# Two score matmuls ahead instead of one in the attention loop of a two-layer kernel

## Chip, cores and metric

The kernel runs on 8 cores of one Trainium2 chip. Each core computes one of the 8 batch rows on its own (2048 tokens of width 1024); the cores exchange nothing. The time is the device time of the slowest core in microseconds (us).

## The reference

Two layers, each a token mixer and a feed-forward block, each followed by an addition of the input and a layer norm. The change lies in the first mixer, causal attention with 16 heads of width 64 and a distance penalty:

```python
q, k, v = (heads(Wq), heads(Wk), heads(Wv))
scores = jnp.einsum('bhqd,bhkd->bhqk', q, k)
pos = jnp.arange(n)
dist = jnp.abs(pos[None, :] - pos[:, None]).astype(scores.dtype)
scores = scores - slopes[:, None, None] * dist
causal = pos[None, :] > pos[:, None]
scores = jnp.where(causal, -jnp.inf, scores)
attn = jax.nn.softmax(scores / math.sqrt(HD), axis=-1)
ctx = jnp.einsum('bhqk,bhkd->bhqd', attn, v)
ctx = ctx.transpose(0, 2, 1, 3).reshape(b, n, d)
return ctx @ Wo + bo
```

The rest (a gated feed-forward block on the top half of the tokens, a recurrent mixer with exponential decay, a second gated feed-forward block) is left as it is by the change.

## The kernel before

All data stay transposed: channels on the partitions, tokens along the free dimension, as eight tiles `XR` (float32) and `XB` (bf16). The stages follow one another with barriers between them: attention (`l0_attn`), layer norm, feed-forward (`l0_ffn`, its loops in `ffn_core`), layer norm, the recurrent mixer (`l1_attn`), layer norm, feed-forward (`l1_ffn`), layer norm. In both feed-forward blocks L788 multiplies by the first weight matrix, L811 and L829 by the second.

`l0_attn` first computes the values of all heads into one tile `VT`, in which each head has 64 columns and a column of ones. Then it goes through 8 pairs of heads. For each pair it loads the weights of queries and keys (L405, L408), multiplies (L435: eight matmuls for 512 tokens) and evicts to `QA` and `KA`, one buffer per head of the pair (L444, L449). Four more rows of `QA` and `KA` carry the distance penalty, so a score matmul contracts over 68 rows.

For each of the two heads it runs four query tiles of 512 queries. Tile `qt` sees `4*qt + 4` blocks of 128 keys, one key step each: 4, 8, 12 and 16 steps, 40 a head, 640 in all. A step consists of

- L467, on TensorE (PE): the score matmul, 128 keys by 512 queries, into one of three PSUM banks `Psc`;
- L476, on ScalarE (ACT): the exponential from PSUM into one of three bf16 tiles `PBt`;
- L484, on VectorE (DVE), in the last four steps of a tile only: the product with a causal mask of zeros and ones;
- L495, on PE: the context matmul, which adds values times `PBt` into the tile's own bank `pcx` (65 rows, the last of them the sum of the exponentials).

L467, L476 and L484 are issued by `emit_S`, L495 by `emit_ctx`. Each engine executes its instructions in the order of these calls; each instruction waits by semaphores for what it reads and for the last users of what it overwrites. So the order of the calls sets the order of the matmuls on PE. It is written out by hand in a small loop:

```python
                    emit_S(kts[0])
                    for idx in range(len(kts)):
                        if idx + 1 < len(kts):
                            emit_S(kts[idx + 1])
                        emit_ctx(idx)
```

After a tile L510 and L517 evict the sums and the context. After the four tiles of a head the sums are inverted on ACT (L526, L529), broadcast on PE (L539) and multiplied into the context (L545). After all heads comes the output projection (L569).

Of the kernel before, what the change touches and what calls it, by code (L numbers as in the profile page):

```python
# [139 lines left out]
class Build:  # L140
# [189 lines left out]
    def l0_attn(self):  # L330
# [72 lines left out]
        def prefetch_w(hp):  # L403
            wqb, wkb = WQB[0], WKB[0]
            tq = em.dma("gpsimd", lambda e, p=hp, b=wqb: e.dma_start(  # L405
                out=b.ap[:], in_=wq[p]), after=wqb.wdeps())
            wqb.wrote(tq)
            tk = em.dma("gpsimd", lambda e, p=hp, b=wkb: e.dma_start(  # L408
                out=b.ap[:], in_=wk[p]), after=wkb.wdeps())
            wkb.wrote(tk)  # L410
# [12 lines left out]
        for hp in range(H // 2):  # L423
            qa2 = [QA[0], QA[1]]
            ka2 = [KA[0], KA[1]]
            wqb, wkb = WQB[0], WKB[0]
            prefetch_w(hp)
            prefetch_bufs(hp, 0)
            prefetch_bufs(hp, 1)
            for (bufs, wbuf, Ps) in ((qa2, wqb, Pq), (ka2, wkb, Pk)):  # L430
                for tt in range(NTT):
                    col = tt * 512
                    mm = None
                    for kc in range(NC):
                        mm = em.op("tensor", lambda e, k=kc, w=wbuf, P=Ps, c=col: e.matmul(  # L435
                            P.ap[:], w.ap[:, k * 128:(k + 1) * 128],
                            self.XB[k].ap[:, c:c + 512],
                            start=(k == 0), stop=(k == NC - 1)),
                            after=(wbuf.rdeps() + self.XB[kc].rdeps() +
                                   (Ps.wdeps() if kc == 0 else [])))  # L440
                        wbuf.read(mm)
                        self.XB[kc].read(mm)
                    Ps.wrote(mm)
                    ev0 = em.op("vector", lambda e, P=Ps, b=bufs[0], c=col: e.tensor_copy(  # L444
                        b.ap[0:64, c:c + 512], P.ap[0:64, :]),
                        after=Ps.rdeps() + bufs[0].wdeps())
                    Ps.read(ev0)
                    bufs[0].wrote(ev0)
                    ev1 = em.op("vector", lambda e, P=Ps, b=bufs[1], c=col: e.tensor_copy(  # L449
                        b.ap[0:64, c:c + 512], P.ap[64:128, :]),  # L450
                        after=Ps.rdeps() + bufs[1].wdeps())
                    Ps.read(ev1)
                    bufs[1].wrote(ev1)
            for i in range(2):
                h = 2 * hp + i
                qa, ka = qa2[i], ka2[i]
                for qt in range(NTT):
                    qcol = qt * 512
                    pcx = Pcx[qt % 2]
                    kts = list(range(0, min(4 * qt + 4, 16)))  # L460
                    pend = []
                    def emit_S(kt):
                        psc = Psc[pbi[0] % 3]
                        pb = PB[pbi[0] % 3]
                        pbi[0] += 1
                        tmm = em.op("tensor", lambda e, P=psc, k=kt, q=qcol,
                                    kb=ka, qb=qa: e.matmul(  # L467
                            P.ap[:], kb.ap[0:68, k * 128:(k + 1) * 128],
                            qb.ap[0:68, q:q + 512], start=True, stop=True),
                            after=ka.rdeps() + qa.rdeps() + psc.wdeps())  # L470
                        ka.read(tmm)
                        qa.read(tmm)
                        psc.wrote(tmm)
                        dv = 4 * qt - kt
                        bcol = h * 19 + (dv + 3)
                        tex = em.op("scalar", lambda e, P=psc, b=pb, bc=bcol: e.activation(  # L476
                            b.ap[:], P.ap[:], AF.Exp, scale=0.125,
                            bias=BSP.ap[:, bc:bc + 1]),
                            after=psc.rdeps() + pb.wdeps() + BSP.rdeps())
                        psc.read(tex)  # L480
                        pb.wrote(tex)
                        j = kt - 4 * qt
                        if j >= 0:
                            tmk = em.op("vector", lambda e, b=pb, jj=j: e.tensor_tensor(  # L484
                                b.ap[:], b.ap[:], M01.ap[:, jj * 512:(jj + 1) * 512],
                                ALU.mult), after=pb.wdeps() + M01.rdeps())
                            M01.read(tmk)
                            pb.wrote(tmk)
                        pend.append((kt, pb))
                    def emit_ctx(idx):  # L490
                        kt, pb = pend[idx]
                        first = (idx == 0)
                        last = (idx == len(kts) - 1)
                        tcx = em.op("tensor", lambda e, P=pcx, b=pb, k=kt, hh=h,
                                    f=first, l=last: e.matmul(  # L495
                            P.ap[0:65, :],
                            VT.ap[:, (k * H + hh) * 65:(k * H + hh) * 65 + 65],
                            b.ap[:], start=f, stop=l),
                            after=pb.rdeps() + VT.rdeps() + (pcx.wdeps() if first else []))
                        pb.read(tcx)  # L500
                        VT.read(tcx)
                        if last:
                            pcx.wrote(tcx)
                    emit_S(kts[0])
                    for idx in range(len(kts)):
                        if idx + 1 < len(kts):
                            emit_S(kts[idx + 1])
                        emit_ctx(idx)
                    denr = DENR[0]
                    td = em.op("vector", lambda e, P=pcx, d=denr, q=qcol: e.tensor_copy(  # L510
                        d.ap[0:1, q:q + 512], P.ap[64:65, :]),
                        after=pcx.rdeps() + denr.wdeps())
                    pcx.read(td)
                    denr.wrote(td)
                    cc = h // 2
                    rbase = (h % 2) * 64
                    te = em.op("vector", lambda e, P=pcx, ch=cc, rb=rbase, q=qcol: e.tensor_copy(  # L517
                        CTX[ch].ap[rb:rb + 64, q:q + 512], P.ap[0:64, :]),
                        after=pcx.rdeps() + CTX[cc].wdeps())
                    pcx.read(te)  # L520
                    CTX[cc].wrote(te)
                    norm_jobs.append((h, qt, hp % 2))
                if True:
                    denr = DENR[0]
                    rbr = RBR[0]
                    tl = em.op("scalar", lambda e, d=denr: e.activation(  # L526
                        d.ap[:], d.ap[:], AF.Ln), after=denr.wdeps())
                    denr.wrote(tl)
                    tx = em.op("scalar", lambda e, d=denr, r=rbr: e.activation(  # L529
                        r.ap[:], d.ap[:], AF.Exp, scale=-1.0),  # L530
                        after=[tl] + rbr.wdeps())
                    denr.read(tx)
                    rbr.wrote(tx)
                    cc = h // 2
                    rbase = (h % 2) * 64
                    for qt in range(NTT):
                        qcol = qt * 512
                        pbc = Pbc2[qt % 2]
                        tbc = em.op("tensor", lambda e, r=rbr, P=pbc, q=qcol: e.matmul(  # L539
                            P.ap[:], self.OB1.ap[:], r.ap[0:1, q:q + 512],  # L540
                            start=True, stop=True),
                            after=[tx] + pbc.wdeps())
                        rbr.read(tbc)
                        pbc.wrote(tbc)
                        tn = em.op("vector", lambda e, ch=cc, rb=rbase, q=qcol, P=pbc: e.tensor_tensor(  # L545
                            CTX[ch].ap[rb:rb + 64, q:q + 512],
                            CTX[ch].ap[rb:rb + 64, q:q + 512], P.ap[0:64, :],
                            ALU.mult), after=CTX[cc].wdeps() + pbc.rdeps() + [tbc])
                        pbc.read(tn)
                        CTX[cc].wrote(tn)  # L550
# [813 lines left out]
```

How the kernel before makes its waits and increments, by code:

```python
            def body(e, _eng=eng_name):  # L103
                for (eng, waits, fn, inc) in self.q:
                    if eng != _eng:
                        continue
                    for (sem, v) in waits:
                        e.wait_ge(sem, v)
                    if fn is None:
                        continue
                    instr = fn(e)
                    if inc is not None:
                        instr.then_inc(*inc)
```

## Time and profile before

| | |
|---|---|
| median of 2 runs | 3834.72 us (3790.3 to 3879.13) |
| the profiled execution | 3790.01 us |
| its span on the slowest core (core 1) | 3788.4 us |
| PE busy with matmuls | 2355.2 us, 62% of the span |
| PE weight loads | 814.7 us, 22% |
| DVE | 1245.8 us, 33% |
| ACT | 968.9 us, 26% |
| POOL | 598.4 us, 16% |
| mean granted clock of TensorE | 0.714 |

Busy times are sums over stages that follow one another and are bound by different engines, so no engine's share over the whole span says what bounds a stage. A matmul's duration in the trace covers its way through the array; matmuls overlap, so the distance from one start to the next (the pitch) says more than the duration. The granted clock is 1.00 at 2.4 GHz and 0.50 at 1.2 GHz.

### The profile page before, as it was taken

Reading aid. Unit: us, or ns where it says so; the run is one execution under the profiler, and the core shown is the slowest. Engines: PE = TensorE matmul, PEld = TensorE weight load, DVE = VectorE, ACT = ScalarE, POOL = GpSimd, SP = SyncE. Lnnn points to the kernel's source line nnn. Section 1 sums busy time; section 2 is a strip of 40 time slices with the busy share of each in tenths; the row PEclk is TensorE's granted clock in tenths of the full one; section 3 lists DMA queues with packets and bytes.
Section 4 is the critical chain, followed back from the end, with each engine's and each line's share of the span. In section 5 each row is a group of like instructions: output and inputs, shape, how many; then the busy total and the mean of one; then the engine's idle time right before and its main releaser. Section 6 shows DMA issues by size and latency. Waiting matters only on the chain.

```text
span 3788.4 us, 28744 instructions; the slowest of 8 cores (3771.2 to 3788.4 us)
## 1 busy us (share of the span) xinstructions
PE 2355.2 (62%) x7902; PEld 814.7 (22%) x7902; DVE 1245.8 (33%) x1905; ACT 968.9 (26%) x1369; POOL 598.4 (16%) x592
## 2 busy tenths in 40 slices
PE   3676676676676753487696841555843386786941
PEld 1211111111111210133242300222310132332410
DVE  1223223223323255300001047877656310101045
ACT  0053353353353311111020111434431011110211
POOL 0000000000000024000000026655335000000014
PEclk9856656656656675698898955777965598897955
DMA  6100000000000000399898932411100389898932
GB/s 152 23 1 6 6 1 6 6 1 7 6 1 1 12 12 14 54 154 167 148 171 147 157 55 45 74 39 40 56 14 0 56 153 163 150 167 153 159 67 89
DMA packets 48327, 259.02 MB, mean 68 GB/s; under 512 B 4721, under 2 KB 13234, under 8 KB 20658
## 3 DMA queue, kind: packets, MB, share of 16 engines
q0 software_dynamic: 32256, 222.35, 34.9%
q1 hardware_dynamic: 15794, 34.58, 2.7%
q8 instruction: 74, 1.21, 0.1%
q14 instruction: 75, 0.61, 0.1%
q10 hardware_dynamic: 128, 0.26, 0.0%
HBM read 471.07 MB, written 12.60 MB: 128 GB/s over the span
## 4 chain that ended last, share of the span: by engine, by line
PE 45%; DVE 18%; DMA 15%; issue 8%; ACT 7%; POOL 5%; another core or an unknown queue 2%; DVEq 1%; ACTq 0%; POOLq 0%; SPq 0%
PE P L788 10%; PE P L495 7%; PE P L811 7%; PE P L467 6%; PE P L435 4%; DMA W2B<-W2g 4%; ACT PBt L476 3%; DMA X2B<-W2g 3%; DMA W1B<-W1g 3%; DMA X1B<-W1g 3%; PE P L829 2%; PE P L1099 2%; PE P L371 2%; PE P L569 2%
## 5 line engine op out<-in xcount | busy, mean ns | idle before, releaser
L476 ACT ACTIVATE PBt<-P,BSP 128x512 bf16<-128x512 f32 x640 | 432.3, 687 | 580.1 <-PE P L467 571.9
L495 PE MATMUL P<-PBt,VT 128*65 128x512 bf16 x640 | 387.0, 605 | 158.1 <-DVE PBt L484 110.4
L796 ACT ACTIVATE HB<-P,CP 128x512 bf16<-128x512 f32 x256 | 176.0, 687 | 967.0 <-PE P L788 957.8
L467 PE MATMUL P<-QA,KA 68*128 68x512 bf16 x640 | 385.4, 622 | 8.0 <-DVE KA L444 8.0
L484 DVE TENSOR_TENSOR PBt<-PBt,M 128x512 bf16<-128x512 bf16 x256 | 108.7, 425 | 524.7 <-ACT PBt L476 524.4
L788 PE MATMUL P<-XB,X1B 128*128 128x512 bf16 x1024 | 249.5, 389 | 14.7 <-DMA X1B<-W1g 13.9
L788 PE MATMUL P<-XB,W1B 128*128 128x512 bf16 x1024 | 248.3, 388 | 16.0 <-DMA W1B<-W1g 14.9
L754 DVE SCALAR_TENSOR_TENSOR F0T<-P,CP,GBF 128x512 f32<-128x512 f32 x32 | 23.9, 746 | 589.1 <-PE P L811 401.1
L495 PEld LDWEIGHTS P<-PBt,VT 128*65 128x65 bf16 x640 | 83.3, 130 | 583.0 <-issue 583.0
L1187 DVE SCALAR_TENSOR_TENSOR F1T<-P,CP,XR 128x512 f32<-128x512 f32 x32 | 23.9, 747 | 561.3 <-PE P L811 395.0
L811 PE MATMUL P<-HB,W2B 128*128 128x512 bf16 x768 | 185.3, 379 | 0.2 <-DMA W2B<-W2g 0.2
L811 PE MATMUL P<-HB,X2B 128*128 128x512 bf16 x768 | 185.3, 379 | 0.0
L829 PE MATMUL P<-HB,W2B 128*128 128x512 bf16 x256 | 98.9, 554 | 122.0 <-DMA W2B<-W2g 120.5
L829 PE MATMUL P<-HB,X2B 128*128 128x512 bf16 x256 | 100.6, 562 | 117.3 <-DMA X2B<-W2g 115.3
L245 PE MATMUL P<-XB,OC 128*1 128x512 bf16 x128 | 72.1, 563 | 160.3 <-DVE XB L321 97.2
L1011 PE MATMUL P<-XB,KTA 128*128 128x512 bf16 x256 | 77.1, 450 | 150.4 <-ACT EKb L1018 96.7
L405 POOL DMA_DIRECT2D WQB<-Wqh x8 | 4.2, 528 | 832.0 <-PE P L435 790.0
L788 PEld LDWEIGHTS P<-XB,X1B 128*128 128x128 bf16 x1024 | 101.0, 100 | 147.0 <-issue 36.4
L788 PEld LDWEIGHTS P<-XB,W1B 128*128 128x128 bf16 x1024 | 100.6, 99 | 148.4 <-issue 37.7
L435 PE MATMUL P<-XB,WQB 128*128 128x512 bf16 x256 | 85.4, 494 | 48.3 <-DVE QA L449 41.5
L371 PE MATMUL P<-WVbf,XB 128*128 128x512 bf16 x256 | 60.2, 400 | 74.7 <-DMA WVbf<-Wvh 74.7
L1099 PE MATMUL P<-RWK,OTB 128*128 128x512 bf16 x256 | 66.5, 425 | 49.4 <-DMA OTB<-ot_bf 25.1
(259 smaller groups left out, 3037.9 us busy)
## 6 DMA issues: line engine op xcount, KB each, us to landing
W2B<-W2g POOLq DMA_DIRECT2D x64, 1024.0 KB, 10.8
X2B<-W2g POOLq DMA_DIRECT2D x64, 1024.0 KB, 10.7
W1B<-W1g POOLq DMA_DIRECT2D x32, 1024.0 KB, 12.7
X1B<-W1g POOLq DMA_DIRECT2D x32, 1024.0 KB, 12.9
XR<-xT SPq DMA_DIRECT2D x8, 1024.0 KB
RTA<-rt_bf SPq DMA_DIRECT2D x32, 256.0 KB
OTB<-ot_bf SPq DMA_DIRECT2D x8, 1024.0 KB
yT<-XR SPq DMA_DIRECT2D x8, 1024.0 KB
```

What stands on the lines that cost most here:

```text
L371: mt = em.op("tensor", lambda e, k=kc, ti=tile, P=Pv: e.matmul(P.ap[:], self.XB[k].ap[:, ti * 128:(ti + 1) * 128], WV.ap[:, k * 512:(k + 1 ...
L435: mm = em.op("tensor", lambda e, k=kc, w=wbuf, P=Ps, c=col: e.matmul(P.ap[:], w.ap[:, k * 128:(k + 1) * 128], self.XB[k].ap[:, c:c + 512], ...
L467: kb=ka, qb=qa: e.matmul(P.ap[:], kb.ap[0:68, k * 128:(k + 1) * 128], qb.ap[0:68, q:q + 512], start=True, stop=True),
L476: tex = em.op("scalar", lambda e, P=psc, b=pb, bc=bcol: e.activation(b.ap[:], P.ap[:], AF.Exp, scale=0.125, bias=BSP.ap[:, bc:bc + 1]), af ...
L484: tmk = em.op("vector", lambda e, b=pb, jj=j: e.tensor_tensor(b.ap[:], b.ap[:], M01.ap[:, jj * 512:(jj + 1) * 512], ALU.mult), after=pb.wd ...
L495: f=first, l=last: e.matmul(P.ap[0:65, :], VT.ap[:, (k * H + hh) * 65:(k * H + hh) * 65 + 65], b.ap[:], start=f, stop=l),
L788: mm = em.op("tensor", lambda e, k=kc, q=hq, P=Ph, b=w1b, c=col: e.matmul(P.ap[:], b.ap[:, q * 1024 + k * 128: q * 1024 + k * 128 + 128], ...
L796: ev = em.op("scalar", lambda e, P=Ph, h=hc: e.activation(HBc[h].ap, P.ap[:], act, bias=self.CP.ap[:, b1_off + h:b1_off + h + 1], scale=1. ...
L811: mm = em.op("tensor", lambda e, q=hq, o=oc, b=w2b, h=hc, Pp=P: e.matmul(Pp.ap[:], b.ap[:, q * 1024 + o * 128: q * 1024 + o * 128 + 128], ...
L829: mm = em.op("tensor", lambda e, q=hq, o=oc, b=w2b, h=hc, Pp=P: e.matmul(Pp.ap[:], b.ap[:, q * 1024 + o * 128: q * 1024 + o * 128 + 128], ...
L1011: mm = em.op("tensor", lambda e, k=kc, w=wb, P=Pp, xi=xin, o=off: e.matmul(P.ap[:], w.ap[:, o + k * 128: o + k * 128 + 128], xi[k].ap[:], ...
L1099: mm = em.op("tensor", lambda e, c=cc, o=oi, Pp=Po, r=rwk: e.matmul(Pp.ap[:], OTB.ap[:, c * 512 + o * 128: c * 512 + o * 128 + 128], r.ap[ ...
```

## The change

`emit_S` is called for two steps before the loop, and in the loop for the step two ahead.

```diff
                     emit_S(kts[0])
+                    if len(kts) > 1:
+                        emit_S(kts[1])
                     for idx in range(len(kts)):
-                        if idx + 1 < len(kts):
-                            emit_S(kts[idx + 1])
+                        if idx + 2 < len(kts):
+                            emit_S(kts[idx + 2])
                         emit_ctx(idx)
```

The order of the instructions on PE, at the start of the second query tile of the first head (8 key steps). `P0`, `P1`, `P5` are the three score banks, `P3` the context bank of this tile; S_scalar, S_vector and S_tensor are the semaphores that ACT, DVE and PE count up. Before:

```order
L467 MATMUL P1<-QA0,KA0 128x512 [waits S_tensor,S_scalar]
L467 MATMUL P5<-QA0,KA0 128x512 [waits S_tensor,S_scalar]
L495 MATMUL P3<-PBt1,VT 65x512 [waits S_scalar]
L467 MATMUL P0<-QA0,KA0 128x512 [waits S_tensor]
L495 MATMUL P3<-PBt2,VT 65x512 [waits S_scalar]
L467 MATMUL P1<-QA0,KA0 128x512 [waits S_tensor]
L495 MATMUL P3<-PBt0,VT 65x512 [waits S_scalar]
```

The same place on PE in the changed kernel:

```order
L467 MATMUL P1<-QA0,KA0 128x512 [waits S_tensor,S_scalar]
L467 MATMUL P5<-QA0,KA0 128x512 [waits S_tensor,S_scalar]
L467 MATMUL P0<-QA0,KA0 128x512 [waits S_tensor,S_scalar]
L495 MATMUL P3<-PBt1,VT 65x512 [waits S_scalar]
L467 MATMUL P1<-QA0,KA0 128x512 [waits S_tensor]
L495 MATMUL P3<-PBt2,VT 65x512 [waits S_scalar]
L467 MATMUL P5<-QA0,KA0 128x512 [waits S_tensor]
L495 MATMUL P3<-PBt0,VT 65x512 [waits S_scalar]
```

Three score matmuls, one for each bank, now stand ahead of the first context matmul, and from there on a context matmul has two later score matmuls ahead of it where it had one.

The end of the same tile on PE, its last four steps being the masked ones (their context matmuls wait for S_vector). Before:

```order
L467 MATMUL P0<-QA0,KA0 128x512 [waits S_tensor]
L495 MATMUL P3<-PBt2,VT 65x512 [waits S_vector]
L467 MATMUL P1<-QA0,KA0 128x512 [waits S_tensor]
L495 MATMUL P3<-PBt0,VT 65x512 [waits S_vector]
L467 MATMUL P5<-QA0,KA0 128x512 [waits S_tensor,S_scalar]
L495 MATMUL P3<-PBt1,VT 65x512 [waits S_vector]
L495 MATMUL P3<-PBt2,VT 65x512 [waits S_vector]
L467 MATMUL P0<-QA0,KA0 128x512 [waits S_tensor,S_scalar]
```

The same place on PE in the changed kernel:

```order
L467 MATMUL P1<-QA0,KA0 128x512 [waits S_tensor]
L495 MATMUL P3<-PBt2,VT 65x512 [waits S_vector]
L467 MATMUL P5<-QA0,KA0 128x512 [waits S_tensor,S_scalar]
L495 MATMUL P3<-PBt0,VT 65x512 [waits S_vector]
L495 MATMUL P3<-PBt1,VT 65x512 [waits S_vector]
L495 MATMUL P3<-PBt2,VT 65x512 [waits S_vector]
L467 MATMUL P0<-QA0,KA0 128x512 [waits S_tensor,S_scalar]
```

A tile now ends with three context matmuls in a row where it ended with two; the next tile's first score matmul still stands behind the last of them. The number of matmuls of either kind is the same. ACT, DVE, POOL and SP keep their order. Score matmuls that wait for both S_tensor and S_scalar are 160 before and 208 after.

## Rows read from the trace of the kernel before

**Rows 1.** Page, costliest groups: | busy us, mean ns | idle us before <-releaser.

```profile
L476 ACT ACTIVATE PBt<-P,BSP 128x512 bf16<-128x512 f32 x640 | 432.3, 687 | 580.1 <-PE P L467 571.9
L495 PE MATMUL P<-PBt,VT 128*65 128x512 bf16 x640 | 387.0, 605 | 158.1 <-DVE PBt L484 110.4
L467 PE MATMUL P<-QA,KA 68*128 68x512 bf16 x640 | 385.4, 622 | 8.0 <-DVE KA L444 8.0
L484 DVE TENSOR_TENSOR PBt<-PBt,M 128x512 bf16<-128x512 bf16 x256 | 108.7, 425 | 524.7 <-ACT PBt L476 524.4
```

**Rows 2.** Windows: length, PE, PEld, DVE, ACT, POOL busy, PEclk, DMA, GB/s.

```profile
229.90:235.80 5.90, 3.96 (x9) 0.93 (x9) 2.97 (x6) 2.64 (x4) 0.00 (x0) 0.50 0.00 1
235.80:245.80 10.00, 7.74 (x17) 1.91 (x16) 3.07 (x6) 5.39 (x8) 0.00 (x0) 0.50 0.00 0
245.80:260.10 14.30, 11.51 (x25) 2.90 (x24) 3.07 (x6) 8.03 (x12) 0.00 (x0) 0.50 0.00 1
260.10:278.40 18.30, 15.51 (x33) 3.67 (x31) 3.07 (x6) 10.89 (x16) 0.00 (x0) 0.50 0.00 1
278.40:286.30 7.90, 2.13 (x5) 0.36 (x6) 3.25 (x5) 3.82 (x2) 0.00 (x0) 0.50 0.01 4
286.30:316.10 29.80, 16.77 (x65) 5.96 (x64) 11.21 (x18) 0.00 (x0) 0.92 (x2) 0.93 0.07 9
...
286.20:1280.00 993.80, 689.64 (x1620) 178.78 (x1619) 283.63 (x500) 428.02 (x586) 6.33 (x12) 0.59 0.03 4
...
1610.00:1700.00 90.00, 78.05 (x352) 34.16 (x350) 8.21 (x12) 15.81 (x23) 6.85 (x13) 0.96 0.92 152
```

**Rows 3.** Timeline, unmasked steps of one tile: start us, us, engine, line, operation [idle before].

```profile
204.57 1.27 ACT L476 ACTIVATE PBt<-P,BSP 128x512 bf16<-128x512 f32 x2 [1.86 <-PE P L467]
...
205.81 0.63 PE L467 MATMUL P<-QA,KA 68*128 68x512 bf16 x1
...
206.24 0.63 PE L495 MATMUL P<-PBt,VT 128*65 128x512 bf16 x1
...
206.59 0.69 ACT L476 ACTIVATE PBt<-P,BSP 128x512 bf16<-128x512 f32 x1 [0.75 <-PE P L467]
206.66 0.63 PE L467 MATMUL P<-QA,KA 68*128 68x512 bf16 x1
...
207.42 0.61 PE L495 MATMUL P<-PBt,VT 128*65 128x512 bf16 x1
207.44 0.69 ACT L476 ACTIVATE PBt<-P,BSP 128x512 bf16<-128x512 f32 x1 [0.17 <-PE P L467]
...
209.44 0.61 PE L495 MATMUL P<-PBt,VT 128*65 128x512 bf16 x1
```

**Rows 4.** Timeline, masked steps at the end of the same tile.

```profile
216.69 0.69 ACT L476 ACTIVATE PBt<-P,BSP 128x512 bf16<-128x512 f32 x1 [0.48 <-PE P L467]
...
217.48 0.42 DVE L484 TENSOR_TENSOR PBt<-PBt,M 128x512 bf16<-128x512 bf16 x1 [11.91 <-ACT PBt L476]
...
218.05 0.61 PE L495 MATMUL P<-PBt,VT 128*65 128x512 bf16 x1 [0.66 <-DVE PBt L484]
...
220.60 0.61 PE L495 MATMUL P<-PBt,VT 128*65 128x512 bf16 x1 [0.66 <-DVE PBt L484]
```

**Rows 5.** Timeline: a step at 2.4 GHz, and two groups of a later projection.

```profile
176.56 0.38 PE L467 MATMUL P<-QA,KA 68*128 68x512 bf16 x1
...
177.04 1.33 ACT L476 ACTIVATE PBt<-P,BSP 128x512 bf16<-128x512 f32 x2 [0.79 <-PE P L467]
...
286.27 3.59 PE L435 MATMUL P<-XB,WQB 128*128 128x512 bf16 x8
291.59 1.89 PE L435 MATMUL P<-XB,WQB 128*128 128x512 bf16 x8 [1.73 <-DVE QA L449]
```

**Rows 6.** The page's costliest groups: matmuls of the feed-forward stages.

```profile
L788 PE MATMUL P<-XB,X1B 128*128 128x512 bf16 x1024 | 249.5, 389 | 14.7 <-DMA X1B<-W1g 13.9
...
L811 PE MATMUL P<-HB,X2B 128*128 128x512 bf16 x768 | 185.3, 379 | 0.0
```

## Prediction

> **What bounds the kernel now.** I read the page's costliest groups first, to see which engine the attention loop waits on. In the loop L467 is the score matmul (S below), L476 the exponential, L484 the mask product, L495 the context matmul (C). ACT is busy 432 us there and idle 580 us ahead of L476, nearly all of it waiting for S; the reader is to see that the engine with the necessary work is the one that waits [rows 1]. Then the windows by stage, over one head (229.9 to 286.3 us, query tiles of 4, 8, 12 and 16 key steps): the tiles take 5.9, 10.0, 14.3 and 18.3 us, and 7.9 us go to normalisation, so 56.4 us a head. The granted clock is 0.50, the 1.2 GHz level, in every one of these stretches, and 0.59 over the attention as a whole only because the projections between heads (29.8 us, clock 0.93) run mostly at 2.4 GHz [rows 2].
>
> Then the timeline of one unmasked stretch, step by step [rows 3]. S starts at 205.81, its exp at 206.59 (0.78 us later), its C at 207.42 (0.83 us after the exp's start), the C two steps on at 209.44. So two steps take 2.02 us. The reason is the order on PE: the S for step k+2 stands behind C of step k, so S, exp, C form a loop: pitch from C to the next S 0.42, then 0.78, then 0.83, together 2.03 us, and the loop carries two steps. Within it PE streams four matmuls, from 205.81 to 206.66 two of them in 0.85 us, so 0.425 each, 1.70 of 2.02 us, 84% filled. Neither PE (0.85 us a step) nor ACT (two exps queued together take 1.27 us where one takes 0.69, so 0.58 us a step) is the limit at 1.01 us a step; the loop is.
>
> A masked step has the mask product in the loop [rows 4]: exp starts at 216.69, mask at 217.48, C at 218.05, 1.36 us after the exp. The loop is 0.42 + 0.78 + 1.36 = 2.56 us for two steps, and the next such C is indeed at 220.60, 2.55 us on: 1.28 us a step. A head has 40 steps; the last four of each tile are masked, 16, so 24 are not.
>
> **What the change does to the loop.** It moves every S but the first of a tile ahead of one more C. No instruction is added or removed: 640 S, 640 exps, 640 C, 256 masks [rows 1], no DMA moved, no other queue passed. S of step k+3 now stands behind C of step k, so the loop carries three steps. The three P banks and three PBt buffers just allow it: S of step k+2 reuses the bank that exp k-1 read, and C k-1, which waited for that exp, stands ahead of it in PE's order. Its new second wait, on ACT, appears in 48 more places; bounds are nothing and one matmul pitch at 2.4 GHz, 0.22 us (below), 10 us in all; I take nothing, since the exp is long done and another matmul is streaming.
>
> At 1.2 GHz, unmasked: the loop gives 2.03 / 3 = 0.68 us a step, two matmuls on PE need 0.85. So PE becomes the limit, with no gaps: 0.85 instead of 1.01, 0.16 saved. Masked: 2.56 / 3 = 0.85, the same as PE: 0.43 saved. The last step of each tile gains nothing, because its C waits for its own exp and mask in either order, so 12 masked steps count: 24 x 0.16 + 12 x 0.43 = 9.0 us a head.
>
> At 2.4 GHz the pieces are shorter: S to exp 0.48 (176.56 to 177.04), eight projection matmuls 1.89 us against 3.59, so a pitch of (1.89 - 0.38) / 7 = 0.216 [rows 5]. Unmasked the loop is 0.22 + 0.48 + 0.83 = 1.53, a third of it 0.51; PE needs 0.43; ACT needs 0.58 and is the limit: 0.43 saved. That ACT pitch comes from one pair; the nearest bound above is a whole exp, 0.69, which would give 0.32. I take 0.58, since in that pair ACT really had two scores ready. Masked: (0.22 + 0.48 + 1.36) / 3 = 0.69, 0.59 saved. Sum 24 x 0.43 + 12 x 0.59 = 17.4 us a head (14.8 with the longer exp pitch).
>
> The Trainium skill, "ScalarE: Activation LUTs", section "What ACT_TABLE_LOAD costs", puts an activation with a pointer bias at about 280 ns plus 0.833 ns a column and lets neighbours overlap by about 93 ns; my estimate from that page for 512 columns is 614 ns. The pair in the rows shows 583, and by the page the forecast would come out some 9 us later.
>
> At a tile's start C of step 0 now stands behind three S. It waits anyway 0.78 + 0.83 = 1.61 us at 1.2 GHz, three pitches are 1.28; this cover is enough, and without it the cost would be one pitch, 0.43 x 64 tiles = 27 us. Normalisation and projections keep their order and their cost.
>
> **Which level of the clock.** This decides between 9.0 and 17.4 us a head. The rows show PE at 1.2 GHz through attention, 84% filled with a pause in every pair of steps. They also show what precedes a rise: at 286.27 eight matmuls run solid at 1.2 GHz (3.59 us), and the next eight run at 2.4 (1.89 us). And they show what follows a rise: such a group takes 1.89 us with PE idle 1.73 us ahead of it, so about half of the time is filled, and the clock holds [rows 5]: it is 0.93 over the whole projection [rows 2]. After the change the stream at 1.2 GHz has no pause in unmasked stretches, which is what preceded the rise; at 2.4 GHz it would be 0.43 / 0.58 = 74% filled, more than the projections. So I expect the clock to rise within a head and to fall again in the 7.9 us of normalisation and in the masked first tile.
>
> The Trainium skill, "TensorE: Matmul & The Clock Gate", section "A second HAM failure mode: psum-queue depth-cycling", says that short idles while a kernel cycles through PSUM banks let the clock swing between its levels. The projection rows speak against it here; its outcome is a rival below.
>
> Gain by tile, 1.2 / 2.4 GHz: first 3 x 0.43 = 1.3 / 1.8; second 4 x 0.16 + 1.3 = 1.9 / 3.5; third 8 x 0.16 + 1.3 = 2.6 / 5.2; fourth 12 x 0.16 + 1.3 = 3.2 / 6.9. I take the first two tiles and a quarter of the third at 1.2 GHz: 1.3 + 1.9 + 0.25 x 2.6 + 0.75 x 5.2 + 6.9 = 14.7 us a head; 16 heads, 235 us. The profiled execution took 3790 us (span 3788.4, and some 1.6 around it), so 3790 - 235 = 3555 us. Of the two runs shown, 3790.3 and 3879.1, it equals the lower; the median, 3834.7, lies 45 above, and the forecast is for executions like the profiled one.
>
> **The rivals.** (a) The clock swings: rises and falls, half of every tile at either level. For it: a head's later tiles still have masked steps and tile ends, where PE idles. Against it: the projection groups. (9.0 + 17.4) / 2 = 13.2, x 16 = 211: 3579 us.
>
> (b) The clock never leaves 1.2 GHz in attention. For it: 84% filled is already high and did nothing; the solid eight of the projection use all 128 rows of the array, S only 68 [rows 1]; and masked loops only just close. Against it: the stream becomes solid. 9.0 x 16 = 144: 3646 us.
>
> (c) The third buffer does not carry the third step: some wait holds S of step k+2 until exp k is done. Then the loop again carries two steps and nothing changes: 3790 us. For it: three banks for three steps in flight leave no slack. Against it: the order shows the S waiting for nothing later than what C k-1 has already waited for.
>
> (d) Slower: the more attention holds 2.4 GHz on all eight cores, the less the chip grants later, in the feed-forward stages. Place: L788 (2 x 1024 matmuls, one half for each layer) for the first weight matrix and L811 (2 x 768) for the second, 3584 in all, at a mean of 0.389 and 0.379 us now, the 2.4 GHz form [rows 6]. Price: 0.425 - 0.216 = 0.21 us a matmul. It turns the gain into a loss above 235 / 0.21 = 1120 of these 3584, and into 2% slower (76 us more) from 1480, 41%. With half of them: 1792 x 0.21 = 376, so 3931 us. Against it: those stages hold a granted clock of 0.96 with PE busy 78 of 90 us [rows 2], straight after other dense stretches.
>
> **How the numbers follow.** Forecast 0.62, (a) 0.10, (b) 0.18, (c) 0.06, (d) 0.04. Forecast, (a) and (b) are each faster by over 2%, about what a measurement of this kernel can tell from no change: 0.90; (c) is within 2%: 0.06; (d) slower: 0.04. The range: all tiles at 2.4 GHz give 3790 - 278 = 3512; I go down to 3500. Upwards (b) is 3646, and 3660 leaves it room; (c), (d) and half a tenth at either edge stay out.
>
> **What would show it.** Right: heads of 41 to 43 us instead of 56.4; L476 pitch near 0.58 in the last tile, its idle near 345 us (580 - 235); granted clock of the attention tiles well above 0.5, 1.0 in the last tile; mean of L467 near 0.45 us. Step at 1.2 GHz: stretches of S and C with a pitch of 0.425 and no idle between. (b) is shown by L467 staying at 0.62 us with heads near 47. (c) by C to C still 2.02 us for two steps. (d) by L788 above 0.45 us. I am wrong if S is seen waiting for ACT, or if the clock drops in stages after 1400 us.

## The result, and the profile after

The changed kernel takes 3589.39 us (median of 11 runs, 3581.92 to 3643.85), the kernel before 3817.09 us beside it (10 runs, 3786.32 to 3937.71). The ratio is 0.9465, 95% interval 0.9418 to 0.9511: faster. The profiled executions are 3790.01 and 3589.39 us, 201 us apart; forecast were 235 and 3555. Medians of a few kernels below lie well above the profiled execution of the same kernel because some of their runs were disturbed; the ratios leave those out, and where there is none, I compare profiled executions.

The gain is where it was expected, and only there. From the first score matmul to the first matmul of the output projection the kernel before takes from 173.2 to 1300.0 us, the changed one from 170.8 to 1096.2; what follows takes 2488.5 and 2491.6 us. So attention lost 201 us and the rest nothing.

The page's costliest groups of the changed kernel (busy us, mean ns | idle us ahead and its releaser); they answer to [rows 1, 6]. Feed-forward lines moved by two, so L790 is the former L788.

```profile
L476 ACT ACTIVATE PBt<-P,BSP 128x512 bf16<-128x512 f32 x640 | 407.6, 692 | 406.7 <-PE P L467 403.4
...
L495 PE MATMUL P<-PBt,VT 128*65 128x512 bf16 x640 | 316.7, 499 | 93.9 <-DVE PBt L484 78.1
L467 PE MATMUL P<-QA,KA 68*128 68x512 bf16 x640 | 305.7, 513 | 8.1 <-DVE KA L444 8.0
L790 PE MATMUL P<-XB,X1B 128*128 128x512 bf16 x1024 | 250.3, 390 | 16.0 <-DMA X1B<-W1g 15.3
...
L484 DVE TENSOR_TENSOR PBt<-PBt,M 128x512 bf16<-128x512 bf16 x256 | 108.8, 426 | 334.3 <-ACT PBt L476 333.7
```

ACT's idle time ahead of the exponentials fell from 580 to 407 us and its busy time from 432 to 408, together 198 us, the gain. The score matmul's mean fell only from 622 to 513 ns: at 2.4 GHz one lasts 0.38 us, so many still run at 1.2 GHz. Its idle time is 8.1 us where it was 8.0, all of it behind L444, ahead of the first S after each of the eight projections: no S waits for ACT.

Windows over the head that answers to [rows 2], tile by tile, its end, and then attention as a whole, changed and (last line) before (length, PE, PEld, DVE, ACT, POOL busy, PEclk, DMA share, GB/s):

```profile
214.95:219.96 5.01, 3.74 (x9) 1.00 (x9) 2.95 (x6) 2.53 (x4) 0.00 (x0) 0.50 0.01 2
219.96:227.94 7.98, 7.37 (x17) 2.17 (x16) 3.07 (x6) 5.28 (x8) 0.00 (x0) 0.50 0.00 0
227.94:238.48 10.54, 9.03 (x25) 3.04 (x24) 3.07 (x6) 7.71 (x12) 0.00 (x0) 0.71 0.00 1
238.48:251.90 13.42, 11.52 (x33) 4.12 (x32) 3.07 (x6) 10.35 (x16) 0.00 (x0) 0.75 0.01 1
251.90:259.81 7.91, 2.12 (x6) 0.33 (x5) 3.22 (x5) 3.82 (x2) 0.00 (x0) 0.66 0.01 4
170.80:1096.20 925.40, 635.66 (x1793) 205.37 (x1794) 317.58 (x561) 469.99 (x673) 7.00 (x14) 0.74 0.04 6
...
173.20:1300.00 1126.80, 772.79 (x1793) 198.67 (x1794) 317.48 (x561) 494.72 (x673) 6.97 (x14) 0.58 0.03 5
```

The two short tiles stay at clock 0.50, the two long ones are at 0.71 and 0.75 here. The fifth window is the normalisation, 7.9 us in both kernels.

The timeline of PE in the changed kernel shows how the clock moves (start us, us, engine, line, operation [idle before]):

```profile
191.90 0.63 PE L467 MATMUL P<-QA,KA 68*128 68x512 bf16 x1
192.32 0.63 PE L495 MATMUL P<-PBt,VT 128*65 128x512 bf16 x1
192.75 0.53 PE L467 MATMUL P<-QA,KA 68*128 68x512 bf16 x1
193.19 0.38 PE L495 MATMUL P<-PBt,VT 128*65 128x512 bf16 x1
...
198.14 0.38 PE L495 MATMUL P<-PBt,VT 128*65 128x512 bf16 x1
...
198.72 0.38 PE L495 MATMUL P<-PBt,VT 128*65 128x512 bf16 x1
...
237.26 0.38 PE L495 MATMUL P<-PBt,VT 128*65 128x512 bf16 x1 [0.20 <-DVE PBt L484]
238.25 0.38 PE L495 MATMUL P<-PBt,VT 128*65 128x512 bf16 x1 [0.62 <-DVE PBt L484]
238.48 0.87 PE L467 MATMUL P<-QA,KA 68*128 68x512 bf16 x3
239.84 0.38 PE L495 MATMUL P<-PBt,VT 128*65 128x512 bf16 x1 [0.49 <-ACT PBt L476]
...
241.00 0.61 PE L495 MATMUL P<-PBt,VT 128*65 128x512 bf16 x1
241.40 0.63 PE L467 MATMUL P<-QA,KA 68*128 68x512 bf16 x1
...
247.38 0.53 PE L467 MATMUL P<-QA,KA 68*128 68x512 bf16 x1
247.74 0.38 PE L495 MATMUL P<-PBt,VT 128*65 128x512 bf16 x1
```

Up to 192.32 S and C alternate with a pitch of 0.425 us and no idle: PE is full at 1.2 GHz. After 192.75 the matmuls take 0.38 us: the granted clock has risen from 0.50 to 1.00. From then on C comes every 0.58 us (198.14, 198.72). At the end of the third tile C waits for the mask, and at the start of the fourth for its first exp: 0.20, 0.62 and 0.49 us of idle. At 241.00 the matmuls are back at 0.61 us, and they run solid at 1.2 GHz until 247.38 (granted clock 0.50), about half of the fourth tile. The same is seen in many heads: within about 2 us of the fourth tile's first exp the granted clock falls in 12 of the 16 heads of this core, and in 7 to 11 on the seven others. The Trainium skill, "TensorE: Matmul & The Clock Gate", section "A second HAM failure mode: psum-queue depth-cycling", describes such a swing between two levels; these rows agree with it, and the projection rows that I set against it do not carry over to a tile's end.

### The profile page after: what moved, and what is told of

Read it like the earlier page. It is cut to its first block, busy times and chain, and to the rows that moved or that the text cites. A ratio compares the mean times of both kernels' runs of the same rounds, so it can differ in the third digit from the quotient of the medians.

```text
span 3587.8 us, 28792 instructions; the slowest of 8 cores (3552.9 to 3587.8 us)
## 1 busy us (share of the span) xinstructions
PE 2223.1 (62%) x7902; PEld 823.2 (23%) x7902; DVE 1246.2 (35%) x1905; ACT 944.4 (26%) x1369; POOL 599.1 (17%) x592
## 4 chain that ended last, share of the span: by engine, by line
PE 42%; DMA 17%; DVE 17%; issue 8%; POOL 7%; ACT 7%; DVEq 1%; ACTq 0%; POOLq 0%; SPq 0%
PE P L790 11%; PE P L813 8%; PE P L467 4%; PE P L495 4%; PE P L435 4%; DMA W2B<-W2g 4%; ACT PBt L476 4%; DMA X2B<-W2g 4%; DMA W1B<-W1g 4%; DMA X1B<-W1g 2%; PE P L831 2%; POOL XR L315 2%; PE P L1101 2%; PE P L371 2%; PE P L571 2%
## 5 line engine op out<-in xcount | busy, mean ns | idle before, releaser
L476 ACT ACTIVATE PBt<-P,BSP 128x512 bf16<-128x512 f32 x640 | 407.6, 692 | 406.7 <-PE P L467 403.4
L495 PE MATMUL P<-PBt,VT 128*65 128x512 bf16 x640 | 316.7, 499 | 93.9 <-DVE PBt L484 78.1
L467 PE MATMUL P<-QA,KA 68*128 68x512 bf16 x640 | 305.7, 513 | 8.1 <-DVE KA L444 8.0
L790 PE MATMUL P<-XB,X1B 128*128 128x512 bf16 x1024 | 250.3, 390 | 16.0 <-DMA X1B<-W1g 15.3
L790 PE MATMUL P<-XB,W1B 128*128 128x512 bf16 x1024 | 248.5, 388 | 16.1 <-DMA W1B<-W1g 15.1
L790 PEld LDWEIGHTS P<-XB,X1B 128*128 128x128 bf16 x1024 | 101.1, 100 | 148.5 <-issue 37.5
L790 PEld LDWEIGHTS P<-XB,W1B 128*128 128x128 bf16 x1024 | 100.7, 100 | 148.6 <-issue 37.7
```

The lines of the kernel that those rows point to most:

```text
L467: kb=ka, qb=qa: e.matmul(P.ap[:], kb.ap[0:68, k * 128:(k + 1) * 128], qb.ap[0:68, q:q + 512], start=True, stop=True),
L495: f=first, l=last: e.matmul(P.ap[0:65, :], VT.ap[:, (k * H + hh) * 65:(k * H + hh) * 65 + 65], b.ap[:], start=f, stop=l),
L790: mm = em.op("tensor", lambda e, k=kc, q=hq, P=Ph, b=w1b, c=col: e.matmul(P.ap[:], b.ap[:, q * 1024 + k * 128: q * 1024 + k * 128 + 128], ...
```

## The experiments

My theory at the start: the order gives the gain of 1.2 GHz (9.0 us a head), and the rest is the clock, which swings at tile ends. The nearest rival: the clock's part is small, and the order alone explains the 201 us. The first two kernels raise the clock without touching the order, the next two keep it low.

**The clock raised, in both orders.** In the kernel before and in the changed one, S runs over all 128 rows instead of 68, with zeros in the rows added; the result and the number of columns stay as they were.

```diff
+        for zb in QA + KA:
+            zb.wrote(em.op("vector", lambda e, b=zb: e.memset(b.ap[64:128, :], 0.0)))
...
-                            P.ap[:], kb.ap[0:68, k * 128:(k + 1) * 128],
-                            qb.ap[0:68, q:q + 512], start=True, stop=True),
+                            P.ap[:], kb.ap[0:128, k * 128:(k + 1) * 128],
+                            qb.ap[0:128, q:q + 512], start=True, stop=True),
```

Expected of the order before:

> Order of the kernel before (one score matmul ahead); the score matmul contracts over 128 rows instead of 68, the added rows of QA and KA being zero, so the result and the columns streamed are the same. Theory (the clock is a cause of its own, and the narrow score matmul helps to hold it down): the granted clock leaves 0.5 in the unmasked stretches, heads take 48 to 51 us instead of 55.5, the time is near 3690 us. Rival (only a stream without pauses lifts the clock, or the clock is not what the steps wait for): heads 55.5 us, 3790 us as before.

Expected of the changed order:

> Changed order (two ahead) with the score matmul over 128 rows as in the run beside it. Theory: the clock rises earlier in a head and does not fall at the ends of the tiles, heads near 40 us instead of 43, about 3540 us. Rival (the 43 us are set by the order and by ACT alone): heads 43 us, 3589 us.

Measured: the order before takes 3743.56 us (ratio 0.9828, 0.9716 to 0.994: faster, but not by a clear 2%), the changed one 3532.33 (0.9316, 0.9294 to 0.9339). Heads take 50.4 and 39.9 us, as both theories said. Windows of the order before with 128 rows: the third and fourth tile of a head, and attention.

```profile
240.14:252.56 12.42, 8.41 (x26) 2.72 (x25) 3.07 (x6) 7.81 (x12) 0.00 (x0) 0.83 0.00 1
252.56:268.40 15.84, 11.74 (x33) 3.37 (x31) 3.07 (x6) 10.79 (x16) 0.00 (x0) 0.81 0.00 1
172.40:1217.30 1044.90, 640.26 (x1793) 187.10 (x1794) 317.55 (x561) 485.32 (x673) 6.93 (x14) 0.76 0.03 5
```

The same windows of the changed order with 128 rows:

```profile
227.28:236.18 8.90, 7.04 (x26) 2.44 (x25) 3.07 (x6) 7.15 (x12) 0.00 (x0) 1.00 0.00 1
236.18:247.40 11.22, 9.49 (x33) 3.21 (x32) 3.07 (x6) 9.46 (x16) 0.00 (x0) 1.00 0.01 1
172.70:1042.80 870.10, 563.47 (x1793) 182.62 (x1794) 317.44 (x561) 450.00 (x673) 6.89 (x14) 0.86 0.04 6
```

In the order before, whose tiles ran at 0.50 [rows 2], they now run at 0.83 and 0.81, although the loop still has its pauses; in the changed order both are at 1.00. So the clock is worth 82 us of attention by itself (1126.8 to 1044.9 us long), and 55 us on top of the changed order (925.4 to 870.1). The pauses at tile ends stay: in the changed order it is 2.2 us from the third tile's last exp to the fourth's first, with 68 and with 128 rows. But in the changed order with 128 rows the clock falls in no fourth tile on any core, where with 68 rows it falls in 7 to 12 of 16. And of the rival "never leaves 1.2 GHz", one argument was right after all: the 68 rows of S were part of what held the clock down.

**The clock kept low.** To keep it there I made C narrower in the changed order. First over 64 of its 128 keys, which leaves out half of the context sum:

```diff
-                            VT.ap[:, (k * H + hh) * 65:(k * H + hh) * 65 + 65],
-                            b.ap[:], start=f, stop=l),
+                            VT.ap[0:64, (k * H + hh) * 65:(k * H + hh) * 65 + 65],
+                            b.ap[0:64, :], start=f, stop=l),
```

> Changed order; the context matmul contracts over 64 of the 128 keys of a block, which leaves out half of the context sum, with the same number of matmuls and columns. It is meant to keep the clock at 1.2 GHz. Theory: clock 0.5 through the heads but for the first tile after a projection, steps of 0.85 us, the 9.0 us a head that the prediction gives to the order alone: heads near 46.5 us, about 3645 us. Rival (the order alone gives the whole gain): heads 43 us, 3589 us.

Measured: 3799.05 us, ratio 0.9889 (0.986 to 0.9919); the profiled execution 3750, over 100 us beyond what either theory said. The clock was 0.50 as wanted, but heads took 54 us instead of 47. The timeline of PE and of its weight loads (PEld):

```profile
246.12 0.61 PE L467 MATMUL P<-QA,KA 68*128 68x512 bf16 x1
246.66 0.13 PEld L495 LDWEIGHTS P<-PBt,VT 64*65 64x65 bf16 x1 [0.44 <-issue]
246.66 0.63 PE L495 MATMUL P<-PBt,VT 64*65 64x512 bf16 x1
...
247.22 0.10 PEld L467 LDWEIGHTS P<-QA,KA 68*128 68x128 bf16 x1 [0.44 <-issue]
247.23 0.61 PE L467 MATMUL P<-QA,KA 68*128 68x512 bf16 x1
```

From S to C it is 0.54 us and from C to S 0.57, where it was 0.425. Each weight load now starts when its own matmul does; it no longer runs beside the matmul ahead, and the two pitches together are 0.26 us longer than twice 0.425, the two loads together 0.23 us long. So this kernel changed two things, and says nothing on the question. With 96 of 128 keys (a quarter of the sum left out; the edit is the same with 96 for 64):

> Changed order; the context matmul contracts over 96 of the 128 keys of a block, which leaves out a quarter of the context sum. In the run with 64 keys the matmuls stood 0.54 to 0.57 us apart instead of 0.425, so it could not tell what the order is worth at 1.2 GHz. Theory A (the wider pitch came from contracting over at most half of the array's rows, which keeps the weight load from running beside the matmul ahead): with 96 rows the pitch is 0.425 again, the clock stays 0.5 in the second to fourth tile, heads take 46.5 us, the attention up to the output projection ends near 1157 us, about 3645 us in all. Theory B (any narrower context matmul costs pitch): heads near 54 us as with 64 keys, about 3745 us. Rival of the prediction (the order alone gives the whole gain): heads 43 us, 3589 us.

The same view with 96 rows:

```profile
254.88 0.63 PE L467 MATMUL P<-QA,KA 68*128 68x512 bf16 x1
254.88 0.18 PEld L495 LDWEIGHTS P<-PBt,VT 96*65 96x65 bf16 x1 [0.28 <-issue]
255.30 0.63 PE L495 MATMUL P<-PBt,VT 96*65 96x512 bf16 x1
255.30 0.15 PEld L467 LDWEIGHTS P<-QA,KA 68*128 68x128 bf16 x1 [0.24 <-issue]
```

The load for the C of 255.30 starts at 254.88, beside S, and the pitch is 0.42 again. Its windows: third and fourth tile, and attention.

```profile
236.35:247.74 11.39, 10.78 (x25) 3.46 (x24) 3.07 (x6) 8.04 (x12) 0.00 (x0) 0.50 0.00 1
247.74:262.40 14.66, 14.05 (x33) 4.72 (x31) 3.07 (x6) 10.78 (x16) 0.00 (x0) 0.50 0.00 1
175.00:1159.20 984.20, 727.52 (x1779) 229.37 (x1795) 317.62 (x561) 487.62 (x673) 6.90 (x14) 0.60 0.03 6
```

Theory A holds for the pitch; why 64 rows lose the overlap is not shown by it. The time is 3660.67 us (ratio 0.9632, 0.9609 to 0.9655). At clock 0.50 PE is busy 14.05 of 14.66 us of the fourth tile: this is the 1.2 GHz limit, the order without the clock. The kernels side by side: length of attention in each profiled execution, a head (first S of a pair's first head to the first S of its second, mean of eight), and the granted clock over attention:

| order | clock low | as the kernels stand | S over 128 rows |
|---|---|---|---|
| before | 1126.8 us, head 55.8 us, clock 0.58 (it stands so) | | 1044.9 us, head 50.4 us, clock 0.76 |
| changed | 984.2 us, head 47.0 us, clock 0.60 (96 keys) | 925.4 us, head 43.1 us, clock 0.74 | 870.1 us, head 39.9 us, clock 0.86 |

Of the 201.4 us between 1126.8 and 925.4, 142.6 are the order at the low clock, and 58.8 the clock that the order sets free; over the eight cores the three lengths range from 1125 to 1129, from 978 to 985 and from 917 to 928 us. That the order alone explains the result falls: at the low clock it misses it by 59 us.

**Can more be had?** With S over 68 rows the clock falls behind the pauses at tile ends, so I carried the changed order across them: S of the next tile, and of the pair's second head, is issued two steps ahead like any other, and the normalisation's matmuls stand 15 steps later (for a pair's second head, behind the next projections).

```diff
+            steps = [(i, qt, kt) for i in range(2) for qt in range(NTT)
+                     for kt in range(4 * qt + 4)]
...
+            emit_S(0)
+            emit_S(1)
+            for n in range(len(steps)):
+                if n + 2 < len(steps):
+                    emit_S(n + 2)
+                emit_ctx(n)
+                if n == 40 + 14:
+                    flush_norm()
```

With S over 68 rows:

> Changed order carried across the ends of tiles and across the two heads of a pair: the score matmuls of the next tile or head are issued two steps ahead as inside a tile, and the normalisation matmuls of a head are issued 15 steps into the next head or after the next projections. Score matmul over 68 rows. Theory (the clock falls in the pauses of PE at tile ends and in normalisation): clock near 1.0 in most of the attention, a pair of heads near 60 us instead of 86, about 3380 us. Rival (the clock falls because of the narrow score matmul even without pauses): clock near 0.7, a pair near 70 us, about 3460 us.

With S over 128 rows:

> The run beside it with the score matmul over 128 rows. Theory: the clock stays at 2.4 GHz, ACT is the limit with 80 exps at 0.58 us and two times 4 us for the inversion of the sums, a pair of heads near 58 us, about 3350 us. Rival (something else than ACT limits a step at 2.4 GHz, as the masked steps' loop of 0.69 us): a pair near 63 us, 3390 us.

Measured: 3478.79 us with 68 rows (ratio 0.9134, 0.91 to 0.9169), nearer to the rival's 3460 than to the theory's 3380. With 128 rows the profiled execution took 3454.6 us (fastest run 3449.38, median 3498.83, no ratio): 105 above the theory's 3350, 65 above the rival's 3390. Attention as a whole, with 68 and with 128 rows:

```profile
174.60:971.10 796.50, 562.24 (x1793) 193.01 (x1794) 317.67 (x561) 459.81 (x673) 6.96 (x14) 0.84 0.04 7
...
175.20:955.50 780.30, 540.32 (x1793) 188.04 (x1794) 317.53 (x561) 456.63 (x673) 6.91 (x14) 0.88 0.04 7
```

The clock was there (0.84 and 0.88). So the rival's reason falls although its time came nearer: with 68 rows and without the pauses at tile ends, the clock on this core falls in no first head of a pair and in no fourth tile, but in the first and the third tile of every second head. Something else took the time. Timeline of the kernel with 128 rows, at the border of a pair's two heads and at the start of the next projections (ACTq are DMA issues on ACT's queue):

```profile
305.78 0.38 PE L492 MATMUL P<-QA,KA 128*128 128x512 bf16 x1
...
306.21 1.91 ACT L551 ACTIVATE DENR<-DENR 1x2048 f32<-1x2048 f32 x1 [1.34 <-DVE DENR L536]
308.21 1.91 ACT L554 ACTIVATE RBR<-DENR 1x2048 bf16<-1x2048 f32 x1
310.03 1.80 ACT L501 ACTIVATE PBt<-P,BSP 128x512 bf16<-128x512 f32 x3
...
311.37 0.61 PE L524 MATMUL P<-PBt,VT 128*65 128x512 bf16 x1 [5.21 <-DVE PBt L509]
...
324.16 0.69 ACT L501 ACTIVATE PBt<-P,BSP 128x512 bf16<-128x512 f32 x1 [2.74 <-PE P L492]
...
341.47 1.91 ACT L551 ACTIVATE DENR<-DENR 1x2048 f32<-1x2048 f32 x1 [2.00 <-DVE DENR L536]
...
343.55 0.25 ACTq L419 DMA_DIRECT2D QA<-augq  x1
...
345.43 0.69 DVE L474 CAST QA<-P 64x512 bf16<-64x512 f32 x1 [2.32 <-DMA QA<-augq]
...
346.26 1.01 PE L460 MATMUL P<-XB,WQB 128*128 128x512 bf16 x3 [4.02 <-DVE QA L474]
```

First heads of a pair took 27.0 us, 3.8 above ACT's 40 x 0.58 = 23.2; second heads 35.8 from their first exp to the end of their last. Two stalls make the difference, and the clock falls behind both (the second in six of the eight pairs):

- In the first tile (7.0 us from first to last exp, 2.5 in a first head) the inversion of the denominators (L551, L554: 3.82 us on one partition) stands on ACT ahead of the next exps; PE, with two scores ahead, idles 5.21 us, and its next matmul takes 0.61 us, the 1.2 GHz form.
- In the third tile (10.5 us, 7.1 in a first head) the four normalisation matmuls, the later ones of which wait for products on DVE, stand on PE ahead of the next S, and ACT waits 2.74 us.

At the pair's end the load of QA stands on ACT's queue behind the first instruction of the inversion, and the projection waits 4.02 us; all waits of the projections for QA come to 70 us, where they were 55 in the changed order. A pair takes 62.6 us from its first exp to the end of its last, near the rival's 63, but from there to the next pair's first exp it is still 36.6 us, after 40.4 in the changed order. The stalls that I removed from PE came back on ACT and, in part, at another place on PE.

**Three ahead.** On the changed order with 128 rows, one more S ahead, with a fourth score bank and a fourth PBt:

```diff
-        Psc = [self.P[0], self.P[1], self.P[5]]
+        Psc = [self.P[0], self.P[1], self.P[5], self.P[4]]
...
+                    emit_S(kts[2])
                     for idx in range(len(kts)):
-                        if idx + 2 < len(kts):
-                            emit_S(kts[idx + 2])
+                        if idx + 3 < len(kts):
+                            emit_S(kts[idx + 3])
                         emit_ctx(idx)
```

> The run with two ahead and the score matmul over 128 rows, with three score matmuls ahead, a fourth score bank (the projections' bank) and a fourth PBt. Theory: at 2.4 GHz the loop of an unmasked step over three steps (0.51 us) already lies below ACT's 0.58, so unmasked steps gain nothing; only masked steps (0.69) can come down to 0.58: 12 x 0.11 = 1.3 us a head, attention up to the output projection about 20 us shorter than 1041 us, about 3510 us. Rival (the loop still limits unmasked steps): 40 x 0.1 = 4 us a head, 64 us, about 3470 us. Rival (the extra score matmul at a tile's start delays the first context matmul): no gain or a few us more than 1041.

Measured: the profiled execution 3498.61 us against 3536.22 with two ahead (median 3632.66 of 3 runs, no ratio); attention takes 835 us instead of 870, 35 less, between the theory's 20 and the rival's 64. ACT's timeline over the four tiles of one head:

```profile
214.06 2.42 ACT L478 ACTIVATE PBt<-P,BSP 128x512 bf16<-128x512 f32 x4 [4.09 <-PE P L544]
218.34 4.73 ACT L478 ACTIVATE PBt<-P,BSP 128x512 bf16<-128x512 f32 x8 [1.86 <-PE P L469]
224.51 7.04 ACT L478 ACTIVATE PBt<-P,BSP 128x512 bf16<-128x512 f32 x12 [1.44 <-PE P L469]
232.99 9.35 ACT L478 ACTIVATE PBt<-P,BSP 128x512 bf16<-128x512 f32 x16 [1.44 <-PE P L469]
```

ACT runs each tile in one piece: (9.35 - 0.69) / 15 = 0.577 us a step, masked steps among them. Against two ahead, first exp to last (mean over the heads) is shorter by 0.67, 0.80, 0.52 and 0.56 us. The third and fourth tile gain nearly the same, though the fourth has four more unmasked steps: these gained nothing, they were at ACT's limit already. Nor had the masked steps a pitch of 0.69: with two ahead at clock 1.00 the exps of a fourth tile stand 0.57 to 0.59 us apart up to the last, which comes 1.05 us behind the one before, because its S stands on PE behind the first C that waits for a mask product. Three ahead takes that one wait away, and in the first two tiles it shortens the start and raises the clock (0.73 to 0.75 and 0.80 to 0.97). Between the tiles ACT still waits 1.4 to 1.9 us.

## Why the prediction was right, and where it was off

**The loop: right.** Two of its numbers stand in the trace as worked out. At 1.2 GHz PE is full with a pitch of 0.425. At 2.4 GHz ACT sets 0.58: the choice of 0.58 over 0.69 from a single pair was right. The masked price of 0.69 was right only in sum: three such steps were put at 2.07 us, and with 128 rows, at clock 1.00, they take 0.57 + 0.57 + 1.05 = 2.19: two pitches of ACT and one wait. With the clock held low the order gains 143 us where 9.0 x 16 = 144 was forecast.

**The gain by tile at 1.2 GHz: right in sum, the first tile off.** First exp to last, mean over 16 heads, before, with 96 keys, and the gain:

| tile | before, us (clock) | low clock, us (clock) | gain | forecast at 1.2 GHz |
|---|---|---|---|---|
| first | 3.20 (0.68) | 2.44 (0.72) | 0.8 | 1.3 |
| second | 7.46 (0.50) | 5.45 (0.50) | 2.0 | 1.9 |
| third | 11.53 (0.50) | 8.85 (0.50) | 2.7 | 2.6 |
| fourth | 15.61 (0.50) | 12.28 (0.50) | 3.3 | 3.2 |

The first tile has four steps only, so no loop settles there: I priced three masked steps at 0.43 each, but the change moves just one exp out of a wait. With three ahead, all four exps stand in one piece, and the tile's 1.72 us is 3 x 0.58. The first tile's clock before (0.68) also shows that the projections are not the only stretch above 0.50, as the prediction has it: in first heads of a pair 1.00 lasts 1 to 4 us into the tile. The prices of the long tiles are too long before the change and after it: by them the fourth takes 12 x 1.01 + 3 x 1.28 = 16.0 us before and 15 x 0.85 = 12.75 at the low clock. Before, the mask lengthens one pitch of the exps and not three; after, the first three exps stand 0.6 us apart. At the low clock the two errors cancel.

**Which level of the clock: the step that failed.** I took a quarter of the third tile at 1.2 GHz and none of the fourth. In the changed kernel the four tiles take 2.43, 5.44, 8.19 and 10.07 us, at a clock of 0.70, 0.50, 0.67 and 0.85. At the two levels, 0.50 and 1.00, that is (0.67 - 0.5) / 0.5 = 34% of the third tile at 2.4 GHz instead of 75%, and 70% of the fourth instead of 100%. By these shares my own prices give 2.6 + 0.34 x 2.6 = 3.5 and 3.2 + 0.70 x 3.7 = 5.8; measured are 3.3 and 5.5, forecast were 4.55 and 6.9. These are shares of the time; as steps are shorter at 2.4 GHz, they are about 43% and 77% of the steps, and by those my prices give 3.7 and 6.1. So in these two tiles the share is the larger part of the miss, and the price of the upper level the smaller one: with 128 rows, at clock 1.00 and 0.99, the two tiles take 6.80 and 9.12 us, gains of 4.7 and 6.5 where 5.2 and 6.9 were priced, because here the loop's price before is too long and nothing cancels it. The reason for the share is in PE's timeline: the clock rises after a solid stretch, as the projection rows suggested, but with S over 68 rows it falls again over a tile's end and start, not only in the normalisation. That was rival (a); 3579 us, its number, lies nearer to 3589 than mine, in part by luck, for it put half of every tile at either level, and the second tile has nothing at the upper one. The sum over a head: 0.5 us too much in the first tile, 1.2 and 1.4 in the third and fourth, 0.1 too little in the second; against that, 0.9 us between the tiles and in the normalisation, which I had put at nothing. So 14.7 came out as 12.6 us, 201 in all.

**What cost nothing: right.** The 48 added double waits and the extra S at a tile's start: L467 idles 8.1 us as before, and at 239.84 the first C still waits for its exp when three S are through. Normalisation: 7.9 us in both.

**The rivals.** (b), never above 1.2 GHz, falls by the clock of the long tiles; its time, 3646, is what the kernel with 96 keys shows, within 15 us. (c), no third step, falls: C to C is 0.85 us at 1.2 GHz and 0.58 at 2.4, S waits for nothing. (d), a later loss, falls: L790 takes 390 ns on average as against 389 [rows 6], and what follows attention takes 2488.5 and 2491.6 us.

**The checks I named.** Heads of 41 to 43 us: 43.1, just outside. L476's idle near 345: it is 407, of the 62 us between, 34 were not gained, and 25 came off ACT's busy time, which I had left as it was. L467's mean near 0.45: it is 0.513. Clock 1.0 in the last tile: 0.85. The last two say the same as the failed step.

## What to carry to other kernels

Count the steps that a dependence loop carries, divide its length by that, and compare with each engine's pitch at either clock level: this gave the price of the order at the low clock within 2 us. Look besides at the last steps of a loop by themselves: the masked pitch that the rule gave at 2.4 GHz was seen in no exp, one wait at the tile's end was. Price the clock as a share of each stage between the two levels, and look for the pauses at the ends of short stages before granting a stage the higher level; here zeros that fill the array's rows were worth 55 us by a four-line edit, more than a third score ahead (35 us), but only 16 us once the pauses at tile ends were gone (796.5 to 780.3). Before taking a stall from one engine, see what stands in the same place on the next: here the flat order moved a part of it from PE to ACT.

## What was not expected of the hardware

- S over 128 rows, 60 of them zero, raised the granted clock of attention from 0.58 to 0.76 in the order before and from 0.74 to 0.86 in the changed one, with the same columns and the same number of matmuls. Whether the zeros or only the rows matter was not tried apart.
- With C over 64 rows the weight loads stopped running beside the matmul ahead, for S (68 rows) as for C, and the pitch rose from 0.425 to 0.54 and 0.57 us; with 96 rows they ran beside it again. The Trainium skill, "TensorE: Matmul & The Clock Gate", section "Step-by-step: what each phase is for", says that PE takes weight loads ahead of running matmuls when their row groups don't conflict or the spare weight buffer is the target. The rows with 96 and 128 keys agree; those with 64 do not show it, and why is open.
